# A selective scan whose skip term moves to TensorE, whose gate moves to VectorE, and whose driving inputs are shared out anew

## The chip, the cores and the metric

One program runs on one core of a Trainium2 chip. The metric is the device time of one launch in microseconds (us); the times below are medians of several launches. The core has five engines that work side by side, each through its own list of instructions in order, and that wait for one another by semaphores: TensorE (PE in the rows, with its weight loads as PEld), VectorE (DVE), ScalarE (ACT), GpSimd (POOL) and SyncE (SP), which here only issues DMAs.

## The reference, cut to what matters

Four layers run on x of 32 sequences, 256 tokens and 128 channels, each added to its input and normalized: attention, a mixture of experts, a selective scan, and a feed-forward layer in 4-bit floats. The change is in the third.

```python
xc, z = split(x @ W_in.T)                       # 256 channels each
xc = silu(causal_conv(xc) + conv_b)
delta, Bm, Cm = split(xc @ W_x.T)               # 64, 16, 16
delta = softplus(delta @ W_dt.T + b_dt)
deltaA = exp(delta[..., None] * -exp(A_log))    # decay, per channel and state
BX = delta[..., None] * Bm[:, :, None, :] * xc[..., None]     # driving input
hs = scan along the tokens: h = deltaA * h + BX               # 256 channels x 16 states
y = einsum('bldn,bln->bld', hs, Cm) + Dp * xc                 # Dp * xc is the skip term
out = y * silu(z) @ W_out.T                                   # y * silu(z) is the gate
```

## The kernel before

The four layers are stages one after another. The scan stage (`selective_scan`) takes one sequence at a time, which the text calls a round (`q` in the code, 32 of them), in eight units (`g`, 256 in all). A unit is 32 channels by 16 states by 256 tokens: 128 partitions hold 8 channels by 16 states, and four such tiles lie side by side as 1024 elements. All loops are unrolled. Each engine has its own list, written by a loop over a step `s`; `due(s, offset)` puts a part of round q at step 8q + offset. The text names the steps of a round by s modulo 8, step 0 to step 7, and the scans after them.

For each unit:

- `drive` (TensorE): eight transposes turn `w_bx` into `ps_bx` (two buffers in PSUM). For the first unit of a round it waits until ACT, DVE and POOL have all finished their shares of `w_bx` (`bm_act`, `bm_dve`, `bm_pool`).
- `decays` (ScalarE): four exponentials make `decay`, up to three units ahead.
- `scan` (VectorE): one scan over 1024 elements writes `hs` (four buffers).
- `product` (GpSimd): `hs` times C, in place.
- `total` (TensorE): four matmuls of 32 columns each sum over the states into `ps_y`, four units into one half `h` of it.

Once a round:

- `skip` (VectorE, step 2): waits for the eighth `total` of the round before (`sum_ps`) and makes `yv` = xc * Dp + `ps_y` in two instructions; `total` of the next round may write `ps_y` after that (`yv_ok`).
- `gate` (GpSimd, step 3): `gated` = `yv` * silu(z), one buffer. `output` (TensorE, step 2, a round later) multiplies it with W_out.
- The driving input `w_bx` = u * B has 2 x 16 pieces (token half t, state n). VectorE makes t = 0 and 1 with n = 0 to 7 (four instructions of four states, after scans 2, 4, 5, 6); ScalarE makes twelve (`ITEMS`), one state each, after its decays of steps 2, 3, 4 and 6 as 4 + 3 + 2 + 3; GpSimd makes the last four of t = 1 in one instruction at step 3.
- Also on VectorE `residual` (step 3) and `deltas` (step 6, waits for ScalarE's softplus), on ScalarE the convolution's and z's silu with two table loads, the softplus, copies out of PSUM and `normalize`; on TensorE the projections, the convolution (`conv`, four matmuls at step 5 and four at step 6) and `z_rows` (step 7).

The stage's first rounds run beside the end of the experts' layer: GpSimd gathers its last rows by indirect DMAs, VectorE sums and normalizes them.

Of the kernel before, what the change touches and what calls it, by code (L numbers as in the profile page):

```python
# [8 lines left out]
ALU = mybir.AluOpType  # L9
# [3 lines left out]
P = 128  # L13
D = 128
B, L = 32, 256
# [1082 lines left out]
CH = DI // P  # L1098
ROUNDS = B
UNITS = 8  # L1100
# [20 lines left out]
def selective_scan(nc, x_all, routing, w_inT, conv_rep, conv_b, w_xT, w_dtT, a_log, d_skip, w_outT):  # L1121

    with ExitStack() as memory:
# [27 lines left out]
        hs = sb("hs", [P, HB, CT, L])  # L1151
        yv = sb("yv", [P, CH, L])
        gated = sb("gated", [P, CH, L])
        res = sb("res_s", [P, TPB, D])
# [21 lines left out]
                 "bm_act", "bm_dve", "bm_pool", "decay_ok", "bx_ps", "scan_ok", "prod_ok", "sum_ps",  # L1176
                 "yv_ok", "gated_ok", "out_ps", "chain_s", "s_var_ok", "s_pool", "s_rstd_ok", "x3_ok")
        (weights_in, ident_ok, w_ready, a_exp_ok, u_ps, ut_ok, xt_ps, xt_ok, b_ps, b_ok, conv_ps, xc_ok,
         z_ps, sz_ok, xp_ps, dbc_ok, c_saved, c_in, dt_ps, act_s, soft_ok, delta_ok, d_saved, u_ok,
         bm_act, bm_dve, bm_pool, decay_ok, bx_ps, scan_ok, prod_ok, sum_ps,  # L1180
         yv_ok, gated_ok, out_ps, chain_s, var_ok, pool_s, rstd_ok, x3_ok) = (sem(n) for n in names)
        rep_in = [[sem(f"rep_in{h}{k}") for k in range(PAIRS)] for h in range(CH)]
# [4 lines left out]
        with nc.Block() as block:  # L1187
# [55 lines left out]
            def _(pool):  # L1243
# [14 lines left out]

                def gate(q):
                    pool.wait_ge(yv_ok, q + 1)  # L1260
                    pool.wait_ge(sz_ok, q + 1)
                    after(pool, out_ps, q)
                    nc.gpsimd.tensor_tensor(gated[:].rearrange("p h t -> p (h t)"), yv[:].rearrange("p h t -> p (h t)"), sz[:, q % 4],
                                            ALU.mult).then_inc(gated_ok, 1)

                def inputs(q):
# [5 lines left out]
                def spread(q):  # L1272
                    pool.wait_ge(ut_ok, q + 1)
                    pool.wait_ge(b_ok, q + 1)
                    after(pool, bx_ps, UNITS * (q - 1))
                    nc.gpsimd.tensor_tensor(
                        w_bx[:, q % 2, 1, :, 12:16, :],
                        uT[:, 1].rearrange("p (b c) -> p b c", c=C8).unsqueeze(2).to_broadcast([P, CBLK, 4, C8]),
                        b_tok[:, q % 2, 1, 12:16].unsqueeze(1).unsqueeze(3).to_broadcast([P, CBLK, 4, C8]), ALU.mult).then_inc(bm_pool, 1)

# [22 lines left out]
                for s in range(FIRST, LAST + 8):  # L1303
                    for k in GATHERED.get(s, ()):
                        late_results(k)
                    for k in DEVIATED.get(s, ()):
                        late_deviation(k)
                    if 0 <= s - 1 < ALL:
                        product(s - 1)
                    if (q := due(s, -9)) is not None:  # L1310
                        inputs(q)
                    if (q := due(s, -5)) is not None:
                        spread(q)
                    if (q := due(s, 11)) is not None:
                        gate(q)
                    if (q := due(s, 20)) is not None:
                        inverse_deviation(q)

            @block.scalar
            def _(act):  # L1320
# [24 lines left out]
                def activated(q):  # L1345
                    act.wait_ge(conv_ps, q + 1)
                    after(act, yv_ok, q - 3)
                    after(act, u_ok, q - 3)
                    for h in range(CH):
                        last = nc.scalar.activation(xc[:, q % 4, h], ps_a[:, h], ACT.Silu, bias=conv_b_sb[:, h:h + 1])  # L1350
                    last.then_inc(xc_ok, 1)
                    act.wait_ge(z_ps, q + 1)
                    after(act, gated_ok, q - 3)
                    nc.scalar.activation(sz[:, q % 4], ps_b[:].rearrange("p h t -> p (h t)"), ACT.Silu).then_inc(sz_ok, 1)
                    nc.scalar.preload_act_table_set("natural_log_exp_and_others")
# [17 lines left out]

                ITEMS = [(0, n) for n in range(8, DS)] + [(1, n) for n in range(8, 12)]

# [28 lines left out]
                for s in range(FIRST, LAST + 8):  # L1404
# [10 lines left out]
                    if (q := due(s, -16)) is not None:  # L1415
                        activated(q)
                    for offset, a, b in ((-6, 0, 4), (-5, 4, 7), (-4, 7, 9), (-2, 9, 12)):
                        if (q := due(s, offset)) is not None:
                            spread(q, a, b)
# [6 lines left out]
            def _(dve):  # L1426
# [11 lines left out]
                for ks in range(KS):  # L1438
                    nc.vector.tensor_copy(sel_n[:, ks, C8 * ks:C8 * ks + C8], mod8[:]).then_inc(w_ready, 1)

                def deltas(q):
# [26 lines left out]

                def skip(q):
                    dve.wait_ge(sum_ps, (q + 1) * UNITS)  # L1470
                    dve.wait_ge(xc_ok, q + 1)
                    after(dve, gated_ok, q)
                    for h in range(CH):
                        last = nc.vector.scalar_tensor_tensor(yv[:, h], xc[:, q % 4, h], d_sb[:, h:h + 1], ps_y[:, h], ALU.mult, ALU.add)
                    last.then_inc(yv_ok, 1)

# [34 lines left out]
                for s in range(FIRST, LAST + 8):  # L1511
                    if (q := due(s, 10)) is not None:
                        skip(q)
                    if 0 <= s < ALL:
                        scan(s)
                    if (q := due(s, 19)) is not None:
                        residual(q)
                    if (q := due(s, -10)) is not None:
                        deltas(q)
                    for part, offset in enumerate((-6, -4, -3, -2)):  # L1520
                        if (q := due(s, offset)) is not None:
                            spread(q, part)
                    for k in SUMMED.get(s, ()):
                        late_sums(k)
                    for k in NORMED.get(s, ()):
                        late_rows(k)

            @block.tensor
            def _(pe):
# [56 lines left out]
                def output(q):  # L1586
# [6 lines left out]
                    for t in range(TPB):  # L1593
                        for h in range(CH):
                            last = nc.tensor.matmul(ps_b[:, 0, t * D:(t + 1) * D], gated[:, h, t * P:(t + 1) * P], w_out_sb[:, h],
                                                    start=(h == 0), stop=(h == CH - 1))
# [16 lines left out]
                def total(g):  # L1613
                    q, h, ks = split(g)
                    if g == 0:
                        pe.wait_ge(w_ready, 11)
                    pe.wait_ge(prod_ok, g + 1)
                    if g % UNITS == 0:
                        after(pe, yv_ok, q)
                    for j in range(CT):  # L1620
                        last = nc.tensor.matmul(ps_y[32 * j:32 * j + 32, h], sel_n[:, ks], hs[:, g % HB, j], start=(g % KS == 0), stop=(g % KS == KS - 1),  # L1621
                                                tile_position=(0, 32 * j))
# [513 lines left out]
```

## Time and profile before

| | |
|---|---|
| time, median of 3 runs | 2466.28 us (2464.99 to 2466.9) |
| the profiled execution | 2467.09 us, span 2465.4 us |
| scan stage, first to last scan | 1326.2 to 2140.6 us of the span |
| busy over the whole span | PE 87%, DVE 82%, ACT 76%, POOL 61% |
| PE clock over the span | 0.954 of full speed |

The shares over the whole span mix four stages with different limits. What the change is worth is read from the scan stage alone: from which engine has no idle time there, and which wait ends last.

### The profile page before, as it was taken

The numbers are of one execution on the slowest core, as the hardware profiler recorded it, in microseconds if no ns is written. First come the engines' busy times: TensorE is split into PE (matmuls) and PEld (weight loads), VectorE is DVE, ScalarE is ACT, GpSimd is POOL, SyncE is SP. The second block draws the span as 40 slices with busy tenths as digits, with TensorE's granted clock in tenths as the row PEclk, the third lists the DMA queues.
The fourth block names the chain that finished last, engine by engine and source line by source line (L and its number), as shares of the span: only waits on it lengthen the run. The fifth ranks groups of instructions, "written<-read, shape, count | busy, mean of one in ns | idle before, by whom it ended". The sixth has DMA issues, their size and how long they took to land. (4 is left out here: it accounts for less than half of the span.)

```text
span 2465.4 us, 62187 instructions
## 1 busy us (share of the span) xinstructions
PE 2142.1 (87%) x22913; PEld 1460.3 (59%) x22913; DVE 2018.3 (82%) x4720; ACT 1883.0 (76%) x5145; POOL 1511.7 (61%) x1188
## 2 busy tenths in 40 slices
PE   6999999999999999979964888888888887647875
PEld 3666666666666666659953555655555565425554
DVE  4777777777778877757768999999999999779995
ACT  4777777777777777756555999999999999534443
POOL 3344343334443355624466899999999999825553
PEclk9999999999999999989987999999999999768887
DMA  3011100111110011123327788888888888300000
GB/s 94 18 24 24 24 18 22 22 23 22 24 24 15 14 25 28 24 91 95 91 77 167 159 185 186 183 183 184 179 183 186 180 186 185 74 9 18 13 18 22
DMA packets 216944, 203.40 MB, mean 83 GB/s; under 512 B 79649, under 2 KB 145730, under 8 KB 216642
## 3 DMA queue, kind: packets, MB, share of 16 engines
q1 hardware_dynamic: 212546, 191.02, 34.4%
q0 software_dynamic: 4096, 8.40, 1.2%
q8 instruction: 184, 3.01, 0.5%
q14 instruction: 118, 0.97, 0.1%
HBM read 167.38 MB, written 31.98 MB: 81 GB/s over the span
## 5 line engine op out<-in xcount | busy, mean ns | idle before, releaser
L1256 POOL TENSOR_TENSOR hs<-hs,c_rep 128x1024 f32<-128x1024 f32 x256 | 600.9, 2370 | 39.3 <-DVE hs L1466 39.3
L1466 DVE TENSOR_TENSOR_SCAN hs<-decay,ps_bx 128x1024 f32<-128x1024 f32 x256 | 580.8, 2275 | 8.1 <-PE ps_bx L1609 7.2
L518 ACT ACTIVATE probs<-neg_s,neg_max 128x256 f32<-128x256 f32 x1024 | 512.0, 502 | 67.2 <-DVE neg_max L609 66.9
L609 DVE CUSTOM_DVE_ANT_0 neg_s<-clipped,ps_rel 128x256 f32<-128x256 f32 x1024 | 368.9, 416 | 169.0 <-DVE clipped L598 140.1
L1394 ACT ACTIVATE decay<-rep,a_sb 128x255 f32<-128x255 f32 x1024 | 431.6, 498 | 24.8 <-DVE hs L1466 21.3
L526 ACT COPY probsT<-ps_T 128x512 f32<-128x512 f32 x512 | 294.9, 576 | 163.3 <-PE ps_T L771 163.3
L1609 PE MATMUL ps_bx<-ident_s,w_bx 128*128 128x128 f32 x2048 | 279.4, 281 | 129.3 <-DVE hs L1466 61.9
L598 DVE TENSOR_SCALAR clipped<-ps_qk 128x1024 f32<-128x1024 f32 x256 | 312.0, 1219 | 89.1 <-PE ps_qk L747 84.5
L1609 PEld LDWEIGHTS ps_bx<-ident_s,w_bx 128*128 128x128 f32 x2048 | 235.9, 144 | 177.9 <-DVE hs L1466 85.0
L747 PE MATMUL ps_qk<-kT,arena 64*128 64x256 f32 x2048 | 293.2, 405 | 5.5 <-DVE clipped L598 3.5
L758 PE MATMUL ps_rel<-rel_sb,arena 64*32 64x256 f32 x8192 | 281.7, 383 | 5.9 <-POOL arena L422 5.9
L771 PE MATMUL ps_T<-ident_r,probs 128*128 128x128 f32 x2048 | 281.6, 280 | 2.0 <-ACT probsT L526 1.8
L771 PEld LDWEIGHTS ps_T<-ident_r,probs 128*128 128x128 f32 x2048 | 218.9, 141 | 89.0 <-issue 54.1
L448 POOL TENSOR_TENSOR rstd<-mv,cst 128x2 f32<-128x2 f32 x32 | 6.2, 194 | 389.5 <-DVE mv L646 389.5
L747 PEld LDWEIGHTS ps_qk<-kT,arena 64*128 64x128 f32 x2048 | 177.7, 187 | 84.1 <-issue 54.2
L422 POOL TENSOR_TENSOR arena<-q_c,mid 128x1024 f32<-128x1024 f32 x64 | 135.3, 2135 | 123.7 <-DMA q_c<-q_dram 123.7
L518 ACT ACTIVATION_READ_ACCUMULATOR probs<-neg_s,neg_max 128x1 f32 x1024 | 193.5, 189 | 0.0
L1621 PE MATMUL ps_ys<-hs,sel_n 128*32 128x256 f32 x2048 | 168.0, 401 | 26.9 <-POOL hs L1256 26.7
L410 POOL TENSOR_TENSOR arena<-qT,mid 128x1024 f32<-128x1024 f32 x64 | 161.4, 2550 | 47.3 <-ACT qT L507 47.2
L758 PEld LDWEIGHTS ps_rel<-rel_sb,arena 64*32 64x32 f32 x8192 | 124.7, 106 | 82.8 <-issue 43.3
L1383 ACT ACTIVATE w_bx<-uT,b_tok 128x256 f32<-128x256 f32 x384 | 165.9, 498 | 0.0
L1455 DVE TENSOR_TENSOR w_bx<-ps_us,b_tok 128x1024 f32<-128x1024 f32 x128 | 153.7, 1202 | 0.0
(260 smaller groups left out, 3754.2 us busy)
## 6 DMA issues: line engine op xcount, KB each, us to landing
rep<-d_dram SPq DMA_DIRECT2D x128, 1024.0 KB, 7.6
q_c<-q_dram SPq DMA_DIRECT2D x512, 8.0 KB
d_dram<-delta SPq DMA_DIRECT2D x64, 128.0 KB, 2.8
rows_by_expert<-cum SPq DMA_DIRECT2D x20, 256.0 KB, 2.3
rows<-rows_by_expert SPq DMA_DIRECT2D x20, 256.0 KB
outputs_by_expert<-y_st SPq DMA_DIRECT2D x20, 256.0 KB
arena<-in_moe_packed_w SPq DMA_DIRECT2D x1, 4624.0 KB, 15.1
x_st<-in_attn_x SPq DMA_DIRECT2D x32, 128.0 KB, 2.1
```

The lines of the kernel that those rows point to most:

```text
L518: last = nc.scalar.activation(probs[:, u % 2, n], neg_s[:, u % 2, n], ACT.Exp, scale=-1.0, bias=neg_max[:, u % 2, n:n + 1], accum_out=row_ ...
L526: nc.scalar.copy(probsT[:, par, hh, :, :, u, :].rearrange("p t c m -> p c t m"), ps_T[:, hh]).then_inc(evac_done, 1)
L598: nc.vector.tensor_scalar(clipped[:, u % 4], ps_qk[:], -CLIP, CLIP, ALU.max, ALU.min).then_inc(clip_done, 1)
L609: last = nc.vector.tensor_tensor_reduce(out=neg_s[:, u % 2, n], in0=clipped[:, u % 4, hh, c], in1=ps_rel[:, c, hh], scale=-1.0, scalar=3.0 ...
L747: last = nc.tensor.matmul(ps_qk[:, hh, c], q_blk[rows, par, c, 2 * u:2 * u + 2].rearrange("p a h g -> p (a h g)"), kT[rows, par], start=Tr ...
L758: last = nc.tensor.matmul(ps_rel[32 * j:32 * j + 32, c, hh], q_rel[rows, par, a, at:at + 4].rearrange("p h g -> p (h g)"), rel_sb[rows, ST ...
L771: last = nc.tensor.transpose(ps_T[:, hh, c, t], probs[:, u % 2, 2 * hh + c, t * P:(t + 1) * P], ident[:])
L1256: nc.gpsimd.tensor_tensor(hs[:, g % HB], hs[:, g % HB], c_rep[:, q % 3].unsqueeze(1).to_broadcast([P, CT, L]), ALU.mult).then_inc(prod_ok, 1)
L1394: last = nc.scalar.activation(decay[:, g % 4, j, 1:], rep[:, h, 4 * j + ks, 1:], ACT.Exp, scale=a_sb[:, 2, at:at + 1])
L1466: nc.vector.tensor_tensor_scan(hs[:, g % HB].rearrange("p j t -> p (j t)"), decay[:, g % 4].rearrange("p j t -> p (j t)"), ps_bx[:, g % 2] ...
L1609: last = nc.tensor.transpose(ps_bx[:, g % 2, j * L + t * P:j * L + (t + 1) * P], w_bx[:, q % 2, t, block_of].rearrange("p n c -> p (n c)") ...
L1621: last = nc.tensor.matmul(ps_y[32 * j:32 * j + 32, h], sel_n[:, ks], hs[:, g % HB, j], start=(g % KS == 0), stop=(g % KS == KS - 1), tile_ ...
```

## The change

1. The skip term goes to TensorE. `d_diag` holds Dp on the diagonal of two 128 x 128 matrices, made once by two VectorE instructions. At the first unit of each half `h`, `total` first runs one matmul of 128 x 128 by 256 columns, `d_diag` times `xc`, that opens the sum in `ps_y`; it stands ahead of the wait for the unit's `product`.
2. `gate` goes from GpSimd to VectorE, at `skip`'s place: one instruction multiplies `ps_y` with silu(z). `skip`, `yv` and `yv_ok` go. `ps_y` is free again when the gate is done (`gated_ok`).
3. `gated` has two buffers.
4. GpSimd makes six states of t = 1 instead of four (128 x 1536 elements in one instruction), ScalarE ten pieces instead of twelve, as 4 + 2 + 2 + 2.

```diff
-        yv = sb("yv", [P, CH, L])
-        gated = sb("gated", [P, CH, L])
+        d_diag = sb("d_diag", [P, CH, P])
+        gated = sb("gated", [P, 2, CH, L])
...
-                def gate(q):
-                    pool.wait_ge(yv_ok, q + 1)
-                    pool.wait_ge(sz_ok, q + 1)
-                    after(pool, out_ps, q)
-                    nc.gpsimd.tensor_tensor(gated[:].rearrange("p h t -> p (h t)"), yv[:].rearrange("p h t -> p (h t)"), sz[:, q % 4],
-                                            ALU.mult).then_inc(gated_ok, 1)
...
-                        w_bx[:, q % 2, 1, :, 12:16, :],
-                        uT[:, 1].rearrange("p (b c) -> p b c", c=C8).unsqueeze(2).to_broadcast([P, CBLK, 4, C8]),
-                        b_tok[:, q % 2, 1, 12:16].unsqueeze(1).unsqueeze(3).to_broadcast([P, CBLK, 4, C8]), ALU.mult).then_inc(bm_pool, 1)
+                        w_bx[:, q % 2, 1, :, 10:16, :],
+                        uT[:, 1].rearrange("p (b c) -> p b c", c=C8).unsqueeze(2).to_broadcast([P, CBLK, 6, C8]),
+                        b_tok[:, q % 2, 1, 10:16].unsqueeze(1).unsqueeze(3).to_broadcast([P, CBLK, 6, C8]), ALU.mult).then_inc(bm_pool, 1)
...
-                    if (q := due(s, 11)) is not None:
-                        gate(q)
...
-                    after(act, yv_ok, q - 3)
+                    after(act, sum_ps, UNITS * (q - 3) if q > 3 else 0)
...
-                ITEMS = [(0, n) for n in range(8, DS)] + [(1, n) for n in range(8, 12)]
+                ITEMS = [(0, n) for n in range(8, DS)] + [(1, n) for n in range(8, 10)]
...
-                    for offset, a, b in ((-6, 0, 4), (-5, 4, 7), (-4, 7, 9), (-2, 9, 12)):
+                    for offset, a, b in ((-6, 0, 4), (-5, 4, 6), (-4, 6, 8), (-2, 8, 10)):
...
+                for h in range(CH):
+                    nc.vector.tensor_scalar_mul(d_diag[:, h], ident[:], d_sb[:, h:h + 1]).then_inc(w_ready, 1)
...
-                def skip(q):
+                def gate(q):
                     dve.wait_ge(sum_ps, (q + 1) * UNITS)
-                    dve.wait_ge(xc_ok, q + 1)
-                    after(dve, gated_ok, q)
-                    for h in range(CH):
-                        last = nc.vector.scalar_tensor_tensor(yv[:, h], xc[:, q % 4, h], d_sb[:, h:h + 1], ps_y[:, h], ALU.mult, ALU.add)
-                    last.then_inc(yv_ok, 1)
+                    dve.wait_ge(sz_ok, q + 1)
+                    after(dve, out_ps, q - 1)
+                    nc.vector.tensor_tensor(gated[:, q % 2].rearrange("p h t -> p (h t)"), ps_y[:].rearrange("p h t -> p (h t)"), sz[:, q % 4],
+                                            ALU.mult).then_inc(gated_ok, 1)
...
                     if g == 0:
-                        pe.wait_ge(w_ready, 11)
+                        pe.wait_ge(w_ready, 11 + CH)
+                    if g % UNITS == 0:
+                        pe.wait_ge(xc_ok, q + 1)
+                        after(pe, gated_ok, q)
+                    if g % KS == 0:
+                        nc.tensor.matmul(ps_y[:, h], d_diag[:, h], xc[:, q % 4, h], start=True, stop=False)
                     pe.wait_ge(prod_ok, g + 1)
-                    if g % UNITS == 0:
-                        after(pe, yv_ok, q)
                     for j in range(CT):
-                        last = nc.tensor.matmul(ps_y[32 * j:32 * j + 32, h], sel_n[:, ks], hs[:, g % HB, j], start=(g % KS == 0), stop=(g % KS == KS - 1),
+                        last = nc.tensor.matmul(ps_y[32 * j:32 * j + 32, h], sel_n[:, ks], hs[:, g % HB, j], start=False, stop=(g % KS == KS - 1),
                                                 tile_position=(0, 32 * j))
```

TensorE, from step 5 to step 7 of a round: `ps_bx` are the transposes of `drive`, `ps_ys` the sums of `total`, `ps_as` the convolution, `ps_bs` z. Before:

```order
L1609 MATMUL ps_bx<-ident_s,w_bx 128x128 x8
L1621 MATMUL ps_ys<-hs,sel_n 32x256 x4
L1555 MATMUL ps_as<-xT_s,w_conv 128x256 x4
L1609 MATMUL ps_bx<-ident_s,w_bx 128x128 x8
L1621 MATMUL ps_ys<-hs,sel_n 32x256 x4
L1555 MATMUL ps_as<-xT_s,w_conv 128x256 x4
L1609 MATMUL ps_bx<-ident_s,w_bx 128x128 x8
L1621 MATMUL ps_ys<-hs,sel_n 32x256 x4
L1563 MATMUL ps_bs<-xT_s,w_in_sb 128x256 x2
```

The same place of the change:

```order
L1601 MATMUL ps_bx<-ident_s,w_bx 128x128 x8
L1616 MATMUL ps_ys<-hs,sel_n 32x256 x4
L1547 MATMUL ps_as<-xT_s,w_conv 128x256 x4
L1601 MATMUL ps_bx<-ident_s,w_bx 128x128 x8
L1613 MATMUL ps_ys<-xc,d_diag 128x256
L1616 MATMUL ps_ys<-hs,sel_n 32x256 x4
L1547 MATMUL ps_as<-xT_s,w_conv 128x256 x4
L1601 MATMUL ps_bx<-ident_s,w_bx 128x128 x8
L1616 MATMUL ps_ys<-hs,sel_n 32x256 x4
L1555 MATMUL ps_bs<-xT_s,w_in_sb 128x256 x2
```

One matmul stands in front of the sums of step 6, and so ahead of the second half of the convolution and of the next round's first `drive`; another like it stands at step 2.

ScalarE, from step 2 to step 6 of a round: `decay` are four exponentials of a unit, `w_bx` its pieces of the driving input, `ex` the softplus. Before:

```order
L1383 ACTIVATE w_bx<-uT,b_tok 128x32x8 x4
L1394 ACTIVATE decay<-rep,a_sb 128x255 x4
L1383 ACTIVATE w_bx<-uT,b_tok 128x32x8 x3
L1335 COPY xT_s<-ps_as 128x256
L1343 COPY b_tok<-ps_as 128x32
L1394 ACTIVATE decay<-rep,a_sb 128x255 x4
L1383 ACTIVATE w_bx<-uT,b_tok 128x32x8 x2
L1394 ACTIVATE decay<-rep,a_sb 128x255 x4
L1368 ACTIVATE ex<-ps_bs 128x512
L1370 ACTIVATE ex<-ex 128x512
L1372 ACTIVATE ex<-ex 128x512
L1394 ACTIVATE decay<-rep,a_sb 128x255 x4
```

```order
L1374 ACTIVATE w_bx<-uT,b_tok 128x32x8 x4
L1385 ACTIVATE decay<-rep,a_sb 128x255 x4
L1374 ACTIVATE w_bx<-uT,b_tok 128x32x8 x2
L1326 COPY xT_s<-ps_as 128x256
L1334 COPY b_tok<-ps_as 128x32
L1385 ACTIVATE decay<-rep,a_sb 128x255 x4
L1374 ACTIVATE w_bx<-uT,b_tok 128x32x8 x2
L1385 ACTIVATE decay<-rep,a_sb 128x255 x4
L1359 ACTIVATE ex<-ps_bs 128x512
L1361 ACTIVATE ex<-ex 128x512
L1363 ACTIVATE ex<-ex 128x512
L1385 ACTIVATE decay<-rep,a_sb 128x255 x4
```

One piece fewer stands ahead of the softplus; the group that follows the last decay shown has two pieces instead of three as well.

GpSimd, at steps 3 and 4: `hs` are the products, `rstd_s` the four small steps of the inverse deviation. Before:

```order
L1276 TENSOR_TENSOR w_bx<-uT,b_tok 128x32x32
L1263 TENSOR_TENSOR gated<-yv,sz 128x512
L1256 TENSOR_TENSOR hs<-hs,c_rep 128x1024
L1284 TENSOR_TENSOR rstd_s<-mv_s,cst_s 128x2
L1286 TENSOR_TENSOR rstd_s<-rstd_s,cst_s 128x2
```

```order
L1269 TENSOR_TENSOR w_bx<-uT,b_tok 128x32x48
L1256 TENSOR_TENSOR hs<-hs,c_rep 128x1024
L1277 TENSOR_TENSOR rstd_s<-mv_s,cst_s 128x2
L1279 TENSOR_TENSOR rstd_s<-rstd_s,cst_s 128x2
L1281 TENSOR_TENSOR rstd_s<-rstd_s,mv_s 128x2
```

The gate has gone from between the driving input and the next product, and the driving input is half as wide again.

## Rows read from the trace of the kernel before

**Rows 1.** Busy us of PE, PEld, DVE, ACT, POOL, PE clock, DMA share, GB/s, mid-stage.

```profile
1600.00:1700.00 100.00, 85.01 (x681) 59.02 (x683) 97.67 (x85) 99.51 (x230) 96.36 (x60) 1.00 0.83 181
```

**Rows 2.** Decays by line, 1420 to 2077 us: count, busy us, mean ns, idle before.

```profile
L1394 ACT ACTIVATE decay<-rep,a_sb 128x255 f32<-128x255 f32 x832 | 350.4, 498 | 0.0
```

**Rows 3.** Timeline of DVE around one round: start us, us, [idle before <-releaser].

```profile
1622.26 0.87 DVE L1474 SCALAR_TENSOR_TENSOR yv<-xc,d_sb,ps_ys 128x256 f32<-128x256 f32 x2 [0.29 <-PE ps_ys L1621]
1623.05 2.28 DVE L1466 TENSOR_TENSOR_SCAN hs<-decay,ps_bx 128x1024 f32<-128x1024 f32 x1
...
1638.46 0.68 DVE L1445 SCALAR_TENSOR_TENSOR delta<-ps_bs,ex 128x512 f32<-128x512 f32 x1
1639.06 1.21 DVE L1455 TENSOR_TENSOR w_bx<-ps_us,b_tok 128x1024 f32<-128x1024 f32 x1
1640.19 4.54 DVE L1466 TENSOR_TENSOR_SCAN hs<-decay,ps_bx 128x1024 f32<-128x1024 f32 x2
1644.96 2.29 DVE L1466 TENSOR_TENSOR_SCAN hs<-decay,ps_bx 128x1024 f32<-128x1024 f32 x1 [0.22 <-PE ps_bx L1609]
1647.53 0.87 DVE L1474 SCALAR_TENSOR_TENSOR yv<-xc,d_sb,ps_ys 128x256 f32<-128x256 f32 x2 [0.29 <-PE ps_ys L1621]
```

**Rows 4.** Timeline of ACT in the round after.

```profile
1656.26 1.30 ACT L1383 ACTIVATE w_bx<-uT,b_tok 128x256 f32<-128x256 f32 x3
1657.46 0.35 ACT L1335 COPY xT_s<-ps_as 128x256 f32<-128x256 f32 x1
...
1665.20 1.29 ACT L1383 ACTIVATE w_bx<-uT,b_tok 128x256 f32<-128x256 f32 x3
```

**Rows 5.** Timeline of PE in that round.

```profile
1659.07 2.00 PE L1555 MATMUL ps_as<-xT_s,w_conv 128*128 128x256 f32 x8
...
1666.55 1.09 PE L1609 MATMUL ps_bx<-ident_s,w_bx 128*128 128x128 f32 x8 [1.69 <-ACT w_bx L1383]
...
1672.10 0.64 PE L1621 MATMUL ps_ys<-hs,sel_n 128*32 128x256 f32 x8
```

**Rows 6.** Timeline of DVE, three scans of an early round.

```profile
1413.20 6.63 DVE L1466 TENSOR_TENSOR_SCAN hs<-decay,ps_bx 128x1024 f32<-128x1024 f32 x3
```

**Rows 7.** Timeline of POOL in the round of rows 4.

```profile
1650.68 2.37 POOL L1256 TENSOR_TENSOR hs<-hs,c_rep 128x1024 f32<-128x1024 f32 x1 [0.83 <-DVE hs L1466]
1653.01 1.89 POOL L1276 TENSOR_TENSOR w_bx<-uT,b_tok 128x1024 f32<-128x1024 f32 x1
1654.86 1.27 POOL L1263 TENSOR_TENSOR gated<-yv,sz 128x512 f32<-128x512 f32 x1
1656.09 2.36 POOL L1256 TENSOR_TENSOR hs<-hs,c_rep 128x1024 f32<-128x1024 f32 x1
```

**Rows 8.** Groups by line, POOL's dearest operation of 1024 elements (attention).

```profile
L410 POOL TENSOR_TENSOR arena<-qT,mid 128x1024 f32<-128x1024 f32 x64 | 161.4, 2550 | 47.3 <-ACT qT L507 47.2
```

**Rows 9.** Timeline of DVE, the skips that bound the steady rounds.

```profile
1371.56 0.87 DVE L1474 SCALAR_TENSOR_TENSOR yv<-xc,d_sb,ps_ys 128x256 f32<-128x256 f32 x2 [0.29 <-PE ps_ys L1621]
...
1420.06 0.87 DVE L1474 SCALAR_TENSOR_TENSOR yv<-xc,d_sb,ps_ys 128x256 f32<-128x256 f32 x2 [0.23 <-PE ps_ys L1621]
...
2077.22 0.87 DVE L1474 SCALAR_TENSOR_TENSOR yv<-xc,d_sb,ps_ys 128x256 f32<-128x256 f32 x2 [0.29 <-PE ps_ys L1621]
...
2103.63 0.87 DVE L1474 SCALAR_TENSOR_TENSOR yv<-xc,d_sb,ps_ys 128x256 f32<-128x256 f32 x2 [0.39 <-PE ps_ys L1621]
```

**Rows 10.** Timeline of POOL and of DVE as the stage starts.

```profile
1298.86 1.94 POOL L1276 TENSOR_TENSOR w_bx<-uT,b_tok 128x1024 f32<-128x1024 f32 x1
...
1312.86 0.69 DVE L140 TENSOR_TENSOR hs<-hs,share_all 128x512 f32<-128x512 f32 x1 [8.18 <-DMA hs<-outputs_by_expert,slot_i]
```

**Rows 11.** Timeline of PE and of POOL near the stage's end.

```profile
2095.98 1.97 PE L1609 MATMUL ps_bx<-ident_s,w_bx 128*128 128x128 f32 x8 [3.34 <-ACT w_bx L1383]
...
2133.28 1.29 POOL L1263 TENSOR_TENSOR gated<-yv,sz 128x512 f32<-128x512 f32 x1
```

**Rows 12.** Windows as in rows 1, the stretch of that PE row.

```profile
2095.00:2100.00 5.00, 4.02 (x21) 2.88 (x22) 4.38 (x3) 4.88 (x13) 5.00 (x3) 0.50 0.54 141
```

More of the change, by code:

```diff
@@ L1176, in selective_scan @@
                  "bm_act", "bm_dve", "bm_pool", "decay_ok", "bx_ps", "scan_ok", "prod_ok", "sum_ps",
-                 "yv_ok", "gated_ok", "out_ps", "chain_s", "s_var_ok", "s_pool", "s_rstd_ok", "x3_ok")
+                 "gated_ok", "out_ps", "chain_s", "s_var_ok", "s_pool", "s_rstd_ok", "x3_ok")
         (weights_in, ident_ok, w_ready, a_exp_ok, u_ps, ut_ok, xt_ps, xt_ok, b_ps, b_ok, conv_ps, xc_ok,
@@ L1180, in selective_scan @@
          bm_act, bm_dve, bm_pool, decay_ok, bx_ps, scan_ok, prod_ok, sum_ps,
-         yv_ok, gated_ok, out_ps, chain_s, var_ok, pool_s, rstd_ok, x3_ok) = (sem(n) for n in names)
+         gated_ok, out_ps, chain_s, var_ok, pool_s, rstd_ok, x3_ok) = (sem(n) for n in names)
         rep_in = [[sem(f"rep_in{h}{k}") for k in range(PAIRS)] for h in range(CH)]
@@ L1512, in _ @@
                     if (q := due(s, 10)) is not None:
-                        skip(q)
+                        gate(q)
                     if 0 <= s < ALL:
@@ L1594, in output @@
                         for h in range(CH):
-                            last = nc.tensor.matmul(ps_b[:, 0, t * D:(t + 1) * D], gated[:, h, t * P:(t + 1) * P], w_out_sb[:, h],
+                            last = nc.tensor.matmul(ps_b[:, 0, t * D:(t + 1) * D], gated[:, q % 2, h, t * P:(t + 1) * P], w_out_sb[:, h],
                                                     start=(h == 0), stop=(h == CH - 1))
```

## The prediction, made before the changed kernel was run

> **What bounds the kernel now.** The change touches only the scan stage, so I read that stage alone. First the busy time by engine in a stretch of 100 us in its middle [rows 1]: ACT 99.5%, DVE 97.7%, POOL 96.4%, PE 85%, at full PE clock. Three engines are nearly full, so the shares alone do not say which sets the pace. Second, the groups by line over the steady rounds: the decays, 32 a round and 832 in all, thus 26 rounds, have no idle time in front of them [rows 2], although ACT may run three units ahead and would then wait for the scans. An engine that is allowed to run ahead and never waits is the one behind. Third, the steady round itself: the skip starts at 1420.06 and, 26 rounds later, at 2077.22 [rows 9], 657.16 / 26 = 25.28 us a round. Fourth, how ACT's lateness reaches the other engines. Its last pieces of `w_bx` start at 1665.20 and take 1.29, so end at 1666.49 [rows 4]; PE's first `drive` of the next round has by then waited 1.69 us for them and starts at 1666.55 [rows 5]. From there PE works without a gap to the `total` that ends at 1672.10 + 0.64 = 1672.74, 6.2 us later, and the next skip waits for that. So DVE's two idle times of each round, 0.22 before the scan of step 1 at 1644.96 and 0.29 before the skip [rows 3], are ACT's lateness passed on through PE.
>
> How much slack DVE has behind that: from one skip to scan 7 it takes 1640.19 - 1622.26 = 17.93 us [rows 3], with no idle time; the three scans that follow take 1647.53 - 1640.19 = 7.34 with the waits, and 6.63 end to end where nothing holds them [rows 6], some 6.58 up to the next instruction's start, as neighbours overlap by a little. DVE alone would need 17.93 + 6.58 = 24.51. POOL has one idle time of 0.83 to 0.86 a round [rows 7], so it needs about 24.4.
>
> **The change, part by part.**
>
> ACT loses two pieces of `w_bx` a round. Three pieces occupy 1657.46 - 1656.26 = 1.20 us from start to start [rows 4], so one costs 0.40, though a row by itself lasts 0.43 to 0.50 because neighbours overlap. Two are 0.80: ACT's round becomes 25.28 - 0.80 = 24.48.
>
> DVE loses the skip, 1623.05 - 1622.26 = 0.79 from start to start, and gains the gate. `delta` is the nearest row: 512 elements, one operand in PSUM and one in SBUF, 0.60 from its start to the next one's [rows 3]. Net -0.19: 24.51 becomes 24.32. If the gate cost its full row time of 0.68 the net would be -0.11.
>
> POOL loses the gate, 1656.09 - 1654.86 = 1.23, and its `w_bx` grows from 1024 to 1536 elements. The trace has no such width. The lower bound is the present 1.85 (1654.86 - 1653.01) times 1.5 less a fixed part, about 2.70; at the rate of the product, 2.37 us for 1024 [rows 7], it would be 3.55; at the dearest POOL rate of the whole trace, 2.55 [rows 8], 3.83. I take 2.78, simply 1.5 times, as it is the same operation on the same operands. POOL's round is then 24.4 - 1.23 + 0.93 = 24.1, and at the upper bounds 24.9 and 25.15. The Trainium skill ("GPSIMD Engine Reference", section 3.1) puts a two-input elementwise instruction at about 2.6 cycles an element, an estimate of 3.3 us for 1536 elements, by which POOL's round would be 24.65 and POOL the bound. For the present 1024 elements the same rule estimates 2.2, where the row shows 1.89.
>
> PE gains two matmuls a round. The convolution's four matmuls of the same shape take 2.00 us together [rows 5], so 0.5 each, 1.0 a round. The cover: the one at step 6 stands ahead of the second half of the convolution and of the `drive` that now waits 1.69 for ACT, the one at step 2 stands where PE goes on to `output` and then waits for scans. If ACT comes 0.8 earlier, about 0.9 of the 1.69 is left for 0.5 of matmul. Without that cover each would delay a `drive` by 0.5. Its wait for `gated_ok` replaces the one for `yv_ok` at the same place, and the gate is shorter than the skip, so nothing behind it is held longer.
>
> What is late next: `drive` also waits for DVE's share, which ends as scan 7 starts. With ACT's loop at 24.48 and DVE's own at 24.32, ACT still sets the pace, DVE keeps about 0.16 idle a round, and ACT's pieces end some 0.4 after scan 7 has started: 6.2 us of PE behind that fit into 6.58 + 0.16. The second buffer of `gated`, the semaphores and the new wait of `xc` cost nothing here: ACT writes `xc` three rounds apart, and `output` comes a whole round after the gate.
>
> **The sum**, against the profiled execution's own 2467.09 (span 2465.4 and 1.7 around it); the median of the runs is 0.8 lower.
>
> - 26 steady rounds, each -0.80: -20.8.
> - The two rounds before them (1371.56 to 1420.06) are DVE's, with idle times of 0.29 and 0.23 [rows 9]: these and twice 0.19 make -0.9; I take -0.8.
> - Start: POOL's first `w_bx` stands at 1298.86, ahead of the gathers for which DVE waits 8.18 us at 1312.86 [rows 10]. Growing by 0.93 it pushes them: +0.9, between 0 and +0.9. The two instructions for `d_diag` fall in the same start-up and are hidden by that wait.
> - The round from 2077.22 to 2103.63 lasts 26.41 [rows 9]. There PE waits 3.34 for ACT and then its `drive` takes 1.97 instead of 1.09 [rows 5, 11]: the granted clock stands at 0.50 there [rows 12], the lower of the two levels (1.2 of 2.4 GHz), after that idle time. ACT's 0.80 comes off at least; if PE idles less and keeps its clock, up to 2.1. I take -0.8.
> - Last two rounds: DVE's 0.19 twice, and POOL, which trails the scans at the end, loses the gate at 2133.28 in front of its last products: -0.4 and -1.2.
>
> Sum -23.1: 2444.0 against the profiled 2467.09, and 0.8 lower against the median, **2443 us**. Its own range, with a start-up of 0, a kept clock at the end, or 0.15 a round of new idle: 2439 to 2448.
>
> **The rivals.**
>
> *Three full engines queue on one another.* At 24.48, 24.3 and 24.1 of work for a round there is hardly slack, and the waits run in a ring: scan, product, `total`, `drive`, scan. If they add 0.2 to 0.4 a round, it becomes 24.7 to 24.9: 5 to 10 us of the gain are lost, 2448 to 2453. For it: today's three add 0.5 to DVE. Against it: that is accounted for by ACT alone.
>
> *POOL becomes the bound* through its wider instruction. At the product's rate the round is 24.9: 26 x 0.4 = 10.4 instead of 20.8, and the start-up 1.7 instead of 0.9: about 2454. At the dearest rate 25.15: 26 x 0.13 = 3.4, with the start-up at +2.0 and the end at -1.6 about 2463. The row of the present width speaks against both: 1.89 for 1024 elements, the cheaper rate [rows 7]. The Trainium skill's rule named above falls between: 26 x 0.63 = 16, an estimate of about 2448.
>
> *It does not do what it says*: the idle times of DVE belong to the ring of PE, not to ACT. Then only DVE's 0.19 is won, 26 x 0.19 = 5 and the end: about 2460. For it: the round that ends at 1420.06, shorter than the steady ones, already has 0.23 of idle [rows 9]. Against it: the PE stretch of 6.2 us begins with a wait for ACT [rows 5].
>
> *Slower*: POOL's `w_bx` costs more than 1.85 + 1.23 + 0.86 = 3.94 us. From there each further 0.1 adds 2.6 us over 26 rounds; at 4.3 it is +9 and +2.4 at the start, about 2476. Against it: it is 2.6 ns an element, above POOL's dearest rate of 2.5 [rows 8].
>
> **How the numbers follow.** Forecast 0.62, queueing 0.20, POOL the bound 0.09, only DVE's 0.19 0.05, slower 0.04. A change of 0.2%, 5 us, is about what this kernel's measurement can tell from none. Faster: forecast, queueing, nearly all of the POOL case and half of the fourth, 0.92; the same, the rest of these two, 0.04; slower 0.04. The range takes in the forecast's own and the queueing: 2438 to 2454.
>
> **What the profile after would show.** Steady rounds of 24.48 between gates; ACT still without idle time before its decays; DVE's idle times down from 0.51 to 0.1 or 0.2 a round; the wait of PE's first `drive` for ACT at about 0.5 to 0.9; POOL's `w_bx` near 2.8 us, the gate near 0.67, the diagonal matmuls near 0.5 each, PE clock at 1.00. Wrong would make it: idle time of ACT before the decays (then another engine paces), a POOL with no idle time left, PE reaching the first `drive` of a round later than ACT, or a first scan much later than 0.9 us after the present one.

## The result, and the profile after

The changed kernel takes 2442.53 us, the median of 4 runs (2441.79 to 2442.86), beside 2465.64 (2464.71 to 2466.9) for the kernel before on the same chip: a ratio of 0.9906, 95% interval 0.9888 to 0.9923. Its profiled execution lasted 2442.21 us with a span of 2440.1, 25.3 less than before; the medians differ by 23.1.

The middle of the stage first, busy time by engine as in [rows 1]:

```profile
core 0: us, PE busy (x) PEld busy (x) DVE busy (x) ACT busy (x) POOL busy (x), PEclk, DMA share, GB/s
1600.00:1700.00 100.00, 91.12 (x723) 63.26 (x722) 99.24 (x82) 99.51 (x232) 97.55 (x62) 1.00 0.87 189
```

ACT stands where it stood, DVE and POOL have come up beside it, PE has six points more to do at full clock. The groups by line over the steady rounds (1420 to 2050; columns as in [rows 2]):

```profile
L1385 ACT ACTIVATE decay<-rep,a_sb 128x255 f32<-128x255 f32 x826 | 348.4, 500 | 0.0
L1601 PE MATMUL ps_bx<-ident_s,w_bx 128*128 128x128 f32 x1646 | 217.6, 275 | 57.8 <-ACT w_bx L1374 33.3 <-DVE hs L1459 24.4
L1269 POOL TENSOR_TENSOR w_bx<-uT,b_tok 128x1536 f32<-128x1536 f32 x26 | 74.6, 2871 | 0.0
L1466 DVE TENSOR_TENSOR gated<-ps_ys,sz 128x512 f32<-128x512 f32 x25 | 17.3, 693 | 2.8
```

ACT still never waits before its decays, so it still paces. The steady round from VectorE and TensorE, where [rows 3, 5] stood before:

```profile
1632.33 6.63 DVE L1459 TENSOR_TENSOR_SCAN hs<-decay,ps_bx 128x1024 f32<-128x1024 f32 x3
1639.07 0.69 DVE L1466 TENSOR_TENSOR gated<-ps_ys,sz 128x512 f32<-128x512 f32 x1
1639.68 2.28 DVE L1459 TENSOR_TENSOR_SCAN hs<-decay,ps_bx 128x1024 f32<-128x1024 f32 x1
...
1663.55 0.69 DVE L1466 TENSOR_TENSOR gated<-ps_ys,sz 128x512 f32<-128x512 f32 x1
```

```profile
1652.91 0.60 PE L1613 MATMUL ps_ys<-xc,d_diag 128*128 128x256 f32 x2
1653.44 0.64 PE L1616 MATMUL ps_ys<-hs,sel_n 128*32 128x256 f32 x8
1654.01 2.00 PE L1547 MATMUL ps_as<-xT_s,w_conv 128*128 128x256 f32 x8
1657.29 1.09 PE L1601 MATMUL ps_bx<-ident_s,w_bx 128*128 128x128 f32 x8 [1.28 <-ACT w_bx L1374]
```

From gate to gate it is 1663.55 - 1639.07 = 24.48 us. The three scans that were held twice in [rows 3] now run end to end in 6.63, and the gate follows 6.74 after the first of them, so with the 6.58 of the prediction DVE idles about 0.16 a round; by its busy share, 99.24%, it is 0.19. The gate takes 0.61 to the next start; the diagonal matmul (its two rows are one matmul) 0.53; PE still waits 1.28 for ACT. POOL's one idle time fell from 0.83 to 0.32:

```profile
1642.04 2.37 POOL L1256 TENSOR_TENSOR hs<-hs,c_rep 128x1024 f32<-128x1024 f32 x1 [0.32 <-DVE hs L1459]
1644.36 2.88 POOL L1269 TENSOR_TENSOR w_bx<-uT,b_tok 128x1536 f32<-128x1536 f32 x1
```

Where the 25.3 us of the two profiles lie. The round is cut here at the starts of `delta` on DVE, because that instruction stands in both kernels; the numbers are differences of those starts:

| stretch | before | after | difference | forecast |
|---|---|---|---|---|
| up to the first delta | 1293.28 | 1291.55 | -1.73 | none |
| first to second delta | 27.29 | 28.16 | +0.87 | +0.9 |
| second to third | 41.30 | 42.28 | +0.98 | } |
| third to sixth | 74.40 | 72.89 | -1.51 | } -0.8 together |
| 26 steady rounds | 657.15 | 636.37 | -20.78 | -20.8 |
| last delta to the end | 371.98 | 368.85 | -3.13 | -2.4 |

The first line is not the change's: in the eleven experiments below the first delta lies anywhere from 1290.8 to 1296.9. Without it the profiles differ by 23.6.

### The profile page after: what moved, and what is told of

Read it like the earlier page. It is cut to its first block and busy times, and to the rows that moved or that the text cites. A ratio compares the mean times of both kernels' runs of the same rounds, so it can differ in the third digit from the quotient of the medians.

```text
span 2440.1 us, 62285 instructions
## 1 busy us (share of the span) xinstructions
PE 2154.6 (88%) x23041; PEld 1470.1 (60%) x23041; DVE 2009.9 (82%) x4690; ACT 1857.7 (76%) x5081; POOL 1502.4 (62%) x1156
## 5 line engine op out<-in xcount | busy, mean ns | idle before, releaser
L965 ACT ACTIVATE hidden<-ps_h,w_st 128x128 f32<-128x128 f32 x320 | 91.5, 369 | 66.9 <-PE ps_h L1075 66.9
```

## The experiments

Two questions were open: is ACT's lighter share really the cause, and what do the other parts do? The steady rounds below are means from the sixth to the 28th delta; all times are compared with runs of the kernel before on the same chip. In the first four these have a median of 2467.01 us, in the others of 2467.43.

**Each half of the change alone.** `e1_shares` is the kernel before with the new shares (`10:16` on GpSimd, ten pieces on ScalarE), and nothing else of the diff.

> The kernel before with the other shares alone: ACT makes 10 pieces of w_bx, POOL 6 of 16 columns; gate stays on POOL, skip on DVE, one gated buffer. Theory (the shares pay only because the gate leaves POOL): POOL had 0.85 us idle in a round of 25.28 and now takes 0.98 more, so it becomes the bound at about 25.4 a round, ACT shows idle time before the decays, and with about 1 us more at the start the time is 2466 to 2471 us, no gain. Rival (ACT's two pieces are all that counts): rounds of 24.5, DVE's own 24.51 being the next bound, and 2445 to 2449 us.

Measured: 2472.53 us, ratio 1.0023 (1.0013 to 1.0032). `e2_moves` is the changed kernel with the old shares.

```diff
-                        w_bx[:, q % 2, 1, :, 10:16, :],
+                        w_bx[:, q % 2, 1, :, 12:16, :],
...
-                ITEMS = [(0, n) for n in range(8, DS)] + [(1, n) for n in range(8, 10)]
+                ITEMS = [(0, n) for n in range(8, DS)] + [(1, n) for n in range(8, 12)]
```

> The changed kernel with the shares of before: ACT makes 12 pieces, POOL 4 of 16 columns; diagonal matmuls, gate on VectorE and two buffers stay. Theory (ACT paces): rounds of 25.28 as before, no idle time before the decays, POOL idle about 2 us a round, and only the ends gain: 2461 to 2465 us. Rival (the removed POOL gate and the shorter DVE step are what shortens the round, through the ring of PE): rounds of 24.5 to 25.0 and 2443 to 2456 us.

Measured: 2469.76 us, ratio 1.0012 (1.0002 to 1.0021). So neither half alone is faster: the shares alone are 0.23% slower and the moves alone 0.12%, and together they are 0.94% faster. Both times lie above the ranges that the theories gave (2466 to 2471 and 2461 to 2465). In `e1_shares` POOL's groups by line over 1420 to 2050 show the bound:

```profile
L1256 POOL TENSOR_TENSOR hs<-hs,c_rep 128x1024 f32<-128x1024 f32 x199 | 466.2, 2369 | 1.9 <-DVE hs L1466 1.9
L1276 POOL TENSOR_TENSOR w_bx<-uT,b_tok 128x1536 f32<-128x1536 f32 x25 | 71.7, 2869 | 0.0
```

POOL idles 1.9 us in some 25 rounds, 0.08 each; the mean round is 25.49, so POOL needs 25.41, which is the sum expected (25.28 - 0.85 + 0.98). The theory holds for the bound, and the rival of 24.5 falls. But hardly a round lasts 25.4: most go 24.65 and 26.27 by turns, with four of 25.34 to 25.37 between them. The same in `e2_moves`: 24.35 and 26.67 by turns, 25.54 in the mean, where 25.28 was expected, and ACT, which was to have no idle time before its decays, has 3.7 us in 1420 to 2050. TensorE there, at step 7 of two rounds in a row:

```profile
1620.33 1.06 PE L1601 MATMUL ps_bx<-ident_s,w_bx 128*128 128x128 f32 x8 [0.99 <-ACT w_bx L1374]
1621.32 0.64 PE L1616 MATMUL ps_ys<-hs,sel_n 128*32 128x256 f32 x8
1621.89 1.13 PE L1555 MATMUL ps_bs<-xT_s,w_in_sb 128*128 128x256 f32 x4
...
1645.60 1.28 PE L1601 MATMUL ps_bx<-ident_s,w_bx 128*128 128x128 f32 x8 [2.00 <-ACT w_bx L1374]
1646.81 1.08 PE L1616 MATMUL ps_ys<-hs,sel_n 128*32 128x256 f32 x8
1647.82 2.08 PE L1555 MATMUL ps_bs<-xT_s,w_in_sb 128*128 128x256 f32 x4
```

and the windows of 3 us around the second (PE's busy time, granted clock, DMA share):

```profile
1642.00:1645.00 3.00, 1.59 (x8) 1.00 1.05 221
1645.00:1648.00 3.00, 2.40 (x17) 0.73 0.45 125
1648.00:1651.00 3.00, 3.00 (x20) 0.70 0.84 202
```

After an idle time of 2.00 us the sums take 1.08 instead of 0.64 and z 2.08 instead of 1.13: the clock has gone from the higher of its levels (2.4 GHz) to the lower (1.2) for part of two windows. The scans wait for that, ACT gets ahead meanwhile, the next wait is only 0.99, and the round after falls back. In `e1_shares` the wait is one for POOL (1.81 us at 1687.58, the clock then at 0.85 and 0.59).

**Is it the clock?** `e9_moves_diag3` is `e2_moves` with more work on PE.

```diff
                         nc.tensor.matmul(ps_y[:, h], d_diag[:, h], xc[:, q % 4, h], start=True, stop=False)
+                        for _ in range(2 if h == 1 else 0):
+                            nc.tensor.matmul(ps_y[:, h], d_diag[:, h], xc[:, q % 4, h], start=False, stop=False)
```

> The kernel with the moves alone (ACT 12 pieces, POOL 4 of 16 columns, diagonal matmuls, gate on VectorE) and the diagonal matmul at step 6 done three times (its part of the skip term counts three times). In the moves alone, PE waits 2.00 us for ACT in every second round, its granted clock then stands at 0.70 to 0.73 for some 6 us, and the rounds alternate between 24.35 and 26.67, 25.54 in the mean. Theory (the excess over ACT's 25.28 is PE's clock after that wait): 1.06 more of PE in front of the drive shortens the wait to about 1, the clock stays at 1.00, all rounds last 25.28, and the time falls by 5 to 7 us to 2462 to 2465 us although PE has more to do. Rival (PE's work is in the way, or the alternation comes from ACT's lead over the scans): the rounds go on alternating or lengthen, 2469 us or more.

Measured: 2464.57 us, ratio 0.9986 (0.9977 to 0.9996); every steady round lasts 25.26 to 25.28, and in the mid-stage window PE's clock is 1.00. The row that took 1.28 after 2.00 of idle time now reads, the wait alike to 0.01 in each round:

```profile
1615.60 1.09 PE L1601 MATMUL ps_bx<-ident_s,w_bx 128*128 128x128 f32 x8 [1.22 <-ACT w_bx L1374]
```

The theory holds: two more matmuls a round make the kernel some 5 us faster. What the wait must be for the clock to fall stays open: the first two steady rounds of `e2_moves` last 25.3, and PE kept its clock in them after waits as long as the one, 2.09 at 1492.55, with which the alternation begins:

```profile
1441.99 1.09 PE L1601 MATMUL ps_bx<-ident_s,w_bx 128*128 128x128 f32 x8 [2.09 <-ACT w_bx L1374]
```

The four rounds of 25.35 in `e1_shares` are of this kind too: after the wait of 1.82 at 1738.53 the clock is 1.00 from 1738 to 1744, and the round is 0.9 shorter than one in which it falls.

**What bounds next.** `e3_act8` takes two more pieces from ACT (eight, as 4 + 1 + 1 + 2), without giving them to anyone.

```diff
-                ITEMS = [(0, n) for n in range(8, DS)] + [(1, n) for n in range(8, 10)]
+                ITEMS = [(0, n) for n in range(8, DS)]
...
+                for k in range(2):
+                    nc.vector.memset(w_bx[:, k, 1, :, 8:10, :], 0.0)
```

> The changed kernel with ACT making 8 pieces instead of 10; the two left out are zeroed once, so part of the driving inputs of the second half of a round is missing. Theory: ACT needs 23.68 a round, and DVE with 24.32 becomes the bound; rounds of 24.32, ACT idle about 0.6 a round before the decays, DVE idle near 0, 2437 to 2440 us. Rival (three full engines queue on one another, or PE's ring holds the round): rounds stay at 24.48 or are longer, 2442 us or more.

Measured: 2438.85 us, ratio 0.9886 (0.9869 to 0.9902), steady rounds of 24.25. ACT now waits (groups by line, 1420 to 2050), 12.2 / 26 = 0.47 a round, where about 0.6 was expected:

```profile
L1385 ACT ACTIVATE decay<-rep,a_sb 128x255 f32<-128x255 f32 x832 | 353.6, 500 | 12.2 <-DVE hs L1461 12.2
```

and DVE is busy 99.7% of 1600 to 1700. So DVE's own round is 24.25, 0.07 below the sum of the prediction, and no queueing is left over. `e4_act9_pool7` gives one of those pieces to POOL (`9:16`, ScalarE nine pieces as 4 + 2 + 1 + 2).

> The changed kernel with ACT making 9 pieces and POOL 7 of 16 columns. Theory: ACT needs 24.08, DVE 24.32, POOL 24.16 (24.48 less its idle 0.32) plus 0.48 for the wider instruction, 24.64: POOL becomes the bound, rounds of about 24.6, ACT idle before the decays, 2445 to 2449 us. Rival (POOL's idle time understates its slack, ACT alone counts): DVE paces at 24.32 and the time is 2437 to 2440 us.

Measured: 2449.56 us, ratio 0.9922 (0.9905 to 0.9938), 24.66 a round in the mean. Its POOL rows:

```profile
L1256 POOL TENSOR_TENSOR hs<-hs,c_rep 128x1024 f32<-128x1024 f32 x205 | 480.2, 2370 | 2.0 <-DVE hs L1459 2.0
L1269 POOL TENSOR_TENSOR w_bx<-uT,b_tok 128x1792 f32<-128x1792 f32 x26 | 85.7, 3294 | 0.0
```

POOL's need is 24.16 + (3.29 - 2.87) = 24.58, plus its idle 2.0 / 26 = 0.08. The theory holds for the round; the time is 0.6 above its range. Again the rounds are uneven: most last 24.25, DVE's time, while POOL falls behind, until PE has waited 1.22 for a product and its clock stands at 0.50 (1630 to 1633); that round takes 25.8 or 25.9, and POOL catches up. What the clock does to such a round shows in two neighbours, where PE waited the same 1.22 for POOL:

```profile
1605.43 0.64 PE L1616 MATMUL ps_ys<-hs,sel_n 128*32 128x256 f32 x8 [1.22 <-POOL hs L1256]
...
1629.98 1.08 PE L1616 MATMUL ps_ys<-hs,sel_n 128*32 128x256 f32 x8 [1.22 <-POOL hs L1256]
```

From gate to gate the first of these rounds, at full clock, lasts 24.54, the second 25.81.

**The cover of the diagonal matmuls.** Three kernels change their number: none (`e5_no_diag`, without the skip term), three at step 6 (`e6_diag3`) and six (`e7_diag6`). The edits are that of `e9_moves_diag3` on the changed kernel with 2 and 5, and the line taken out (the tile matmuls then open the sum).

> The changed kernel without the two diagonal matmuls of each round: the skip term is left out. Theory (they lie under PE's wait for ACT's pieces): steady rounds unchanged at 24.48, PE's wait for ACT grows from 1.28 to about 1.8, time 2441 to 2444 us; at the start of the stage TensorE may fall to its lower level between 1356 and 1366, as it did before the change, for up to 1 us. Rival (the matmuls stand in the ring of waits): rounds 0.1 to 0.5 shorter, 2430 to 2440 us.

> The changed kernel with the diagonal matmul at step 6 done three times instead of once (its part of the skip term counts three times). Theory (cover of 1.28 us in front of the drive): 1.06 more of PE still fits, rounds 24.48 to 24.6, PE's wait for ACT falls to about 0.2, time 2442 to 2446 us. Rival (PE's order is in the ring and has no cover): about 1 us a round more, 25.5, 2468 to 2472 us.

> The changed kernel with the diagonal matmul at step 6 done six times instead of once (its part of the skip term counts six times): 2.65 us more of PE a round. Theory (cover of 1.28 us): 1.3 to 1.4 us come through, rounds of 25.7 to 25.9, PE no longer waits for ACT in front of the drive, ACT idle before the decays, time 2475 to 2481 us. Rival (PE finds the rest of its idle time elsewhere): rounds of 24.5 to 25.0, 2443 to 2456 us.

Measured: none, 2443.86 us, ratio 0.9905 (0.9888 to 0.9921), rounds of 24.47; three, 2443.82, 0.9908 (0.9892 to 0.9925), 24.47; six, 2461.95, 0.9977 (0.9967 to 0.9986), 25.13. None and three cost nothing in a steady round, as expected. But the sign that `e5_no_diag` was to show did not come: without the matmuls PE waits 1.31 for ACT, not about 1.8 (the rows stand in the next section). TensorE in `e6_diag3`:

```profile
1653.40 0.60 PE L1613 MATMUL ps_ys<-xc,d_diag 128*128 128x256 f32 x2
1653.84 1.03 PE L1615 MATMUL ps_ys<-xc,d_diag 128*128 128x256 f32 x4
1654.79 0.64 PE L1618 MATMUL ps_ys<-hs,sel_n 128*32 128x256 f32 x8
1655.36 2.00 PE L1547 MATMUL ps_as<-xT_s,w_conv 128*128 128x256 f32 x8
1657.78 1.09 PE L1601 MATMUL ps_bx<-ident_s,w_bx 128*128 128x128 f32 x8 [0.42 <-ACT w_bx L1374]
```

Three matmuls take 1.39 us from start to start, so one more costs 0.43, not the 0.53 used. And in `e7_diag6` the `drive` comes 1.83 after the convolution's start, without a wait, where it comes 1657.78 - 1655.36 = 2.42 after it here: 0.17 of slack lies hidden in the convolution's own row, and the cover for more than the one matmul is 1.28 + 0.17 = 1.45. Five more are 2.15 us, 2.15 - 1.45 = 0.70 against 0.65 measured. The theory's mechanism holds, a cover that is used up, but its size was off for these two reasons: 25.13 lies between the two theories' rounds, and the time of 2462 between their times. Without the matmuls the start and the end lose a little in that profile (0.4 us up to the sixth delta, 1.6 behind the last one), too little for the medians to tell.

**The start.** `e8_late_first` puts POOL's first share behind the gathers that DVE waits for.

```diff
+                    if s == -4:
+                        spread(0)
                     for k in DEVIATED.get(s, ()):
                         late_deviation(k)
...
-                    if (q := due(s, -5)) is not None:
+                    if (q := due(s, -5)):
                         spread(q)
```

> The changed kernel in which POOL makes its share of the first round alone behind the gathers of step -4 instead of ahead of them. Theory (the wide first instruction pushes the gathers, for which DVE waits 8.04 us): the first scan comes 2 to 3 us earlier against the start of the stage, everything else is as it is, 2439 to 2441 us. Rival (the first scan waits for something else, for example DVE's share behind the rows that POOL's results stretch): first scan unmoved, 2442.5 us.

Measured: 2441.36 us, ratio 0.9900 (0.9883 to 0.9916). From the first delta to the first scan it is 33.08 us against 33.77 of the changed kernel: 0.7 won, not 2 to 3. DVE's and POOL's rows there:

```profile
1309.49 0.69 DVE L140 TENSOR_TENSOR hs<-hs,share_all 128x512 f32<-128x512 f32 x1 [7.80 <-DMA hs<-outputs_by_expert,slot_i]
1311.85 0.38 DVE L153 BATCH_NORM_AGGREGATE late_mv<-late_stats 128x2 f32<-128x6 f32 x4
1312.27 3.02 DVE L156 TENSOR_SCALAR late_mv<-late_mv 128x4 f32<-128x4 f32 x1
```

```profile
1312.38 2.87 POOL L1269 TENSOR_TENSOR w_bx<-uT,b_tok 128x1536 f32<-128x1536 f32 x1
```

The gathered rows do come 2.48 earlier (1311.97 in the changed kernel; 2.73 against the first delta), but then an instruction of DVE over 128 x 4 elements, which takes 0.17 elsewhere, takes 3.02: as long as POOL's `w_bx` beside it. Theory and rival were both half right. The Trainium skill ("SBUF — State Buffer", section "Who interferes with whom") says that a VectorE instruction in one of its two-port modes, which `tensor_scalar` can enter, contends with GpSimd for a shared pair of ports, and that whoever issues first has the pair for its whole instruction while the other is blocked. These rows agree in part: the two end together, at 1315.29 and 1315.25, but by its row it is VectorE's instruction that starts first, by 0.11. No run here shows that the ports are the cause.

`e10_narrow_start` keeps the old shares in the first two rounds, and `e11_alternate` also lets ScalarE and GpSimd take 9 and 7 instead of 10 and 6 in every odd round after them. Both read their share from one function; it is shown for `e10_narrow_start`, and the other has `10 - q % 2` in place of its `10`.

```diff
+        act_pieces = lambda q: 12 if q < 2 else 10
...
+                    a = act_pieces(q)
...
-                        w_bx[:, q % 2, 1, :, 10:16, :],
+                        w_bx[:, q % 2, 1, :, a:16, :],
```

> The changed kernel with the shares of before in the first two rounds alone (ACT 12 pieces, POOL 4 of 16 columns), and its own shares from the third round on. Theory (the wider POOL instruction costs 0.9 us in each of the first two rounds, where POOL's gathers and small results hold DVE): from the first delta to the second 27.25 instead of 28.16, from the second to the third 41.30 instead of 42.28, afterwards as it is: 1 to 2 us less, 2441 to 2442 us. Rival (ACT's two more pieces in those rounds hold the first drives instead): the two gains come back within the next three rounds, 2443 us.

> As the kernel with the shares of before in the first two rounds, and from then on ACT makes 10 pieces in even rounds and 9 in odd ones, POOL 6 and 7 columns. Theory (ACT 24.48 less half a piece is 24.28, POOL 24.16 plus half a column's 0.47 is 24.40, DVE 24.25): POOL paces at 24.40 in the mean, 2 us less, 2439 to 2441 us. Rival (a POOL that is late only now and then makes PE wait, and PE's clock falls for some us, as with 9 and 7 in all rounds): single rounds of 25.8, mean 24.5 or more, 2442 us or more.

Measured: 2441.88 us, ratio 0.9897 (0.9880 to 0.9913), and 2440.31, 0.9889 (0.9873 to 0.9906). In `e10_narrow_start` the first deltas are 27.14 and 41.32 apart, then 23.94, 24.69 and 24.26 as in the changed kernel: the theory's 2 us are there in the profile (span 2438.1), and nothing is given back. `e11_alternate` runs at 24.25 and 24.39 by turns, 24.385 in the mean with one round of 25.78 (PE's clock at 0.58 from 1894 to 1897): the theory's 24.40, but not without the single long round that the rival expected. Both are below the changed kernel, but by less than the intervals can tell from it.

## Why the prediction was right

**ACT paces, and two pieces are 0.80 a round.** Right: 26 rounds gave 20.78 us, and DVE's waits in [rows 3] went with it. That the pieces are the cause is shown from both sides: with twelve the round is 25.28 again (`e9_moves_diag3`), with eight it goes on down until DVE stops it (`e3_act8`).

**The gate must leave POOL for that.** The prediction credited this as a term of POOL's sum, -1.23 + 0.93, and called it no bound. It is more: with the gate on POOL the new shares make the kernel slower (`e1_shares`). That the skip had to leave VectorE in exchange is argued, not shown: no run keeps the skip there beside the gate. An estimate from the prediction's 24.51 and the gate's 0.61 is 25.1 a round for DVE, above ACT's 24.48. The second buffer of `gated` was not tried alone either.

**POOL's wider instruction.** 2.87 us, not 2.78: 1.52 times the narrow one. The round of POOL is 24.16 for a forecast of 24.1. The Trainium skill's rule ("GPSIMD Engine Reference", section 3.1) gave an estimate of 3.3 and POOL as the bound at 24.65; the row decides against it here. It is also not a straight line: two columns more cost 0.98, a third 0.42.

**The queueing rival** (24.7 to 24.9) did not come: the round is ACT's 24.48 to 0.01. The near miss was another one, which the prediction did not have: PE's clock. In `e1_shares`, `e2_moves` and `e4_act9_pool7` its clock falls after some waits of 1.2 to 2.1 us. In `e1_shares` and `e4_act9_pool7` rounds with the same wait are 0.9 and 1.3 us longer when it falls; in `e2_moves` such a round is 1.4 above ACT's 25.28, and the next gives 0.9 back. That the clock is the cause is shown for `e2_moves` alone, by `e9_moves_diag3`. In the changed kernel PE waits 1.28 and the clock stays, as it did with the 1.69 of [rows 5]; by how much it escapes is not known.

**PE's wait for ACT** was forecast at 0.5 to 0.9 and is 1.28. The step that failed is the cover: the prediction took the 0.80 and the matmul of step 6 from the 1.69 [rows 5], but that matmul mostly takes the place of another wait, the one for POOL's product just ahead of the sums of that step. PE's rows of the kernel before:

```profile
1657.25 1.09 PE L1609 MATMUL ps_bx<-ident_s,w_bx 128*128 128x128 f32 x8 [0.57 <-DVE hs L1466]
1658.50 0.64 PE L1621 MATMUL ps_ys<-hs,sel_n 128*32 128x256 f32 x8 [0.16 <-POOL hs L1256]
...
1660.91 1.04 PE L1609 MATMUL ps_bx<-ident_s,w_bx 128*128 128x128 f32 x8
1662.30 0.64 PE L1621 MATMUL ps_ys<-hs,sel_n 128*32 128x256 f32 x8 [0.35 <-POOL hs L1256]
```

The two `total` stand 1.25 and 1.39 after the `drive` ahead of them. In the changed kernel the first stands 1.02 after it (1648.62 to 1649.64), and the diagonal matmul stands 0.87 after the second `drive` (1652.04 to 1652.91): 0.23 + 0.52 = 0.75 of waiting is gone. With the gate 0.19 shorter than the skip: 1.69 - 0.80 - 0.53 + 0.75 + 0.19 = 1.30. Without the matmul (`e5_no_diag`) the second of these waits is back:

```profile
1458.78 1.03 PE L1601 MATMUL ps_bx<-ident_s,w_bx 128*128 128x128 f32 x8
1460.14 0.64 PE L1614 MATMUL ps_ys<-hs,sel_n 128*32 128x256 f32 x8 [0.33 <-POOL hs L1256]
1460.71 2.00 PE L1547 MATMUL ps_as<-xT_s,w_conv 128*128 128x256 f32 x8
1464.03 1.09 PE L1601 MATMUL ps_bx<-ident_s,w_bx 128*128 128x128 f32 x8 [1.32 <-ACT w_bx L1374]
```

The `total` stands 1.36 after the `drive` there, 0.49 more than 0.87. So the one matmul costs nothing because PE would wait for POOL in its place, and only further ones use up the wait for ACT.

**The start** cost +0.87 as forecast, and then +0.98 a second time in the second round, which the prediction missed. One group of four late rows on DVE (`x_all` from `late_mv`, at 1336.69 before and 1335.85 after) took 6.80 us before and 7.78 after, behind POOL's wider instruction. With narrow shares in these rounds both intervals are back at 27.14 to 27.29 and 41.29 to 41.32 (`e2_moves`, `e9_moves_diag3`, `e10_narrow_start`, `e11_alternate`), so the two costs are that instruction's; with 1792 elements (`e4_act9_pool7`) the intervals grow to 28.70 and 42.68. The rounds after it won 1.51 instead of 0.8, so the sum is off by 0.2 only.

**The end** gave 3.1 us for a forecast of 2.4. Between the last steady gates the round of 26.41 [rows 9] became 24.61, 1.8 less instead of 0.8: PE's wait is still 2.99, but its clock was back after one `drive` and its sums, where it had stayed low for two [rows 12]. The step that failed is that ACT's 0.80 comes off there at least. Where PE kept its clock through that stretch, the round is 24.28 with ten pieces on ACT (`e6_diag3`) and 24.30 with twelve (`e9_moves_diag3`): the pieces hardly count in it, and the clock does, at the 2.1 that the prediction gave as its price. How much is won there is not the change's alone: kernels that differ from it only elsewhere have 25.93 (`e8_late_first`) and 24.96 (`e10_narrow_start`) at that place, so a part of the 1.8 is where the clock happened to fall.

**Luck.** The medians differ by 23.1, to the tenth what the sum gave. The interval of the ratio is about 4 us to either side, and in the profiles the start lost 0.2 more and the end won 0.7 more than forecast. The steady rounds, 20.8 of the 23.1, came out as reasoned; the last tenths are chance.

## What to carry to other kernels

When three engines are nearly full, the one with no idle time before work that it may do ahead is the one to relieve, and its relief must be paid for by an engine that has first been emptied: either half of such a trade alone can cost time. Look for the next bound before moving the last piece: here ACT at 24.48, DVE at 24.25 and POOL at 24.16 leave 0.2 a round for further sharing. And a wait on PE can cost more than its length when the clock falls with it; two filler matmuls a round in a wait that is hidden anyway were free (five were not, and the cover works out at 1.45 us), and in one kernel two of them won 5 us.

## What the runs showed of the hardware that was not expected

- A wait of 2.00 us on PE was followed by 6 us at a mean clock of 0.70 to 0.73 in every second round, so that rounds alternated (24.35 and 26.67) about a mean above the bound (25.54 for 25.28); work added to PE removed it.
- A VectorE instruction of 0.17 us took 3.02 beside a GpSimd instruction of 2.87. The gate, one operand in PSUM, keeps its 0.69 us in the steady rounds, where POOL is busy 97.6% of the time.
- A broadcast product on GpSimd took 1.89, 2.87 and 3.29 us for 1024, 1536 and 1792 elements.
- One matmul of 256 columns ahead of the sums took 0.53 us from its start to theirs; two and five more of it added 0.43 each. Four of the convolution, each with other weights, take 1.83 to the next start, 0.46 each, so the repeated weights make little of the difference.
